# An attention stage on eight cores: score matrices and a transposed numerator in place of prefix sums of outer products

### What does this kernel compute?

```python
q = (elu(q) + 1) * scale;  k = elu(k) + 1          # x @ W_qkv.T, 16 heads of 8
num = (q @ k.T * causal) @ v + q @ S               # S, Z: sums of k v and of k over earlier tokens
den = (q @ k.T * causal).sum(-1) + q @ Z
x = layernorm(x + (num / max(den, 1e-6)) @ W_out.T)
scores = sigmoid(x @ gate_w.T)                     # top 8 of 64, within the best 4 groups
x = layernorm(x + sum_e rw[e] * (silu(x @ Wg[e].T) * (x @ Wu[e].T)) @ Wd[e].T + shared(x))
```

### Which lines change?

The features of keys and queries are computed transposed (features on the partitions, 256 tokens in the columns). The queries are masked into four copies, one for each head of a group, so that one product over 32 partitions gives the scores of four heads (128 by 512); there are four such groups (g) in each of the two tiles. Three groups of a tile are multiplied by the causal matrix on VectorE; the fourth is copied out by ScalarE and then masked by GpSimd. 16 products a tile, with values spread out block by block, give the numerator already transposed; the denominator goes a way of its own over running sums of keys. It is turned over by TensorE (the product with the identity), copied by ScalarE and multiplied in. Input comes in four transfers, and the transfers of the expert weights begin once the third of them has landed. GpSimd makes both parts of weight unit 0, ScalarE copies units 1 to 3 within the attention and the norm, and units 4 and 5 behind the router's sigmoid. Several small operands of the router (scores, masked scores, weights) and of the denominator lie in PSUM instead of SBUF.

The diff, cut to its core:

```diff
+        key_t, query_t, valb = bank[0][:, 0:OWN], bank[1][:, 0:OWN], bank[2][:, 0:OWN]
+        prekv = bank[7]
+        tokb = bank[1]
+        score = [[bank[b] for b in row] for row in ((3, 4, 5, 6), (0, 2, 3, 4))]
+        cumk = bank[1][:, 0:OWN]
+        dpre = [bank[1][:, OWN + HEADS * t:OWN + HEADS * t + HEADS] for t in range(TILES)]
+        dpres = bank[1][:, OWN:OWN + TILES * HEADS]
+        dtot = bank[1][:, OWN + TILES * HEADS:OWN + 2 * TILES * HEADS]
+        rden = bank[1][:, OWN + 2 * TILES * HEADS:OWN + 3 * TILES * HEADS]
+        state = [bank[7][:, SW * n:SW * n + SW] for n in range(2)]
+        states = bank[7][:, 0:2 * SW].rearrange("p (n k) -> p n k", n=2)
+        numt = [bank[5 + t][:, 0:P] for t in range(TILES)]
+        rdtb = bank[7][:, 0:OWN]
+        yb = [bank[0][:, 0:P], bank[2][:, 0:P]]
...
+        lgb = [bank[7][:, 0:NE], bank[2][:, 0:NE]]
+        scb = bank[7][:, OWN:OWN + TILES * NE].rearrange("p (t e) -> p t e", t=TILES)
+        rtb = bank[7][:, 0:OWN]
+        def scratch(lo, width):
+            return bank[2][:, lo:lo + width]
+        gleft = scratch(0, TILES * GROUPS)
+        masked = scratch(2 * TILES * GROUPS, TILES * NE).rearrange("p (t e) -> p t e", t=TILES)
+        wt = scratch(OWN, TILES * (NE + 1)).rearrange("p (t e) -> p t e", t=TILES)
...
-            sp.dma_start(in_kv[:, :], kv_in).then_inc(s_in_kv, 16)
-            sp.dma_start(in_q[:, :], q_in).then_inc(s_in_q, 16)
+            sp.dma_start(in_a[:, :], a_in).then_inc(s_in_a, 16)
+            sp.dma_start(in_b[:, :], b_in).then_inc(s_in_b, 16)
             sp.dma_start(in_const[:, :], const_in).then_inc(s_in_const, 16)
+            sp.dma_start(in_pre[:, :], pre_in).then_inc(s_in_pre, 16)
+            sp.wait_ge(s_in_const, 16)
...
+            G.memset(vx[:, :, :], 0.0).then_inc(s_zero, 1)
+            G.memset(pv[:, :, E:SW], 1.0).then_inc(s_zero, 1)
+            G.memset(ones[:, :], 1.0).then_inc(s_zero, 1)
+            def upper_weights(u):
+                pool.wait_ge(s_raw[u], 16)
+                G.tensor_copy(wh[:, u % W_SLOTS, :], raw[:, u % RAW_SLOTS, :]).then_inc(s_wh0, 1)
+            def causal_part(t):
+                pool.wait_ge(s_att_act, t + 1)
+                part = att[:, t, QUADS - 1, :].rearrange("p (h l) -> p h l", h=HQ)
+                G.affine_select(part, part, pattern=[[0, HQ], [1, P]], compare_op=ALU.is_ge, fill=0.0, base=0,
+                                channel_multiplier=-1).then_inc(s_att_pool, 1)
...
+            pool.wait_ge(s_qx, HQ)
+            upper_weights(0)
+            split_weights(0)
+            for t in range(TILES):
+                causal_part(t)
+            for u in range(1, UNITS):
                 split_weights(u)
...
+            act.wait_ge(s_key, 1)
+            S.activation(nk[:, :], key_t, ACT.Relu, scale=-1.0).then_inc(s_nk, 1)
+            act.wait_ge(s_nk, 1)
+            S.activation(ek[:, :], nk[:, :], ACT.Exp, scale=-1.0).then_inc(s_ek, 1)
+            act.wait_ge(s_query, 1)
+            S.activation(nq[:, :], query_t, ACT.Relu, scale=-1.0).then_inc(s_nq, 1)
+            act.wait_ge(s_nq, 1)
+            S.activation(eq[:, :], nq[:, :], ACT.Exp, scale=-1.0).then_inc(s_eq, 1)
+            act.wait_ge(s_val, 1)
+            for h in range(HQ):
+                S.activation(vx[:, :, (QW + HD) * h:(QW + HD) * h + HD],
+                             valb.rearrange("p (n h d) -> p n h d", h=HQ, d=HD)[:, :, h, :], ACT.Copy)\
+                    .then_inc(s_vx, 1)
             kv = prekv[:, :].rearrange("p (c k) -> p c k", c=PRE_TILES)
-            act.wait_ge(s_prekv, PRE_TILES)
-            S.activation(pex[:, :, :], kv[:, :, 0:E], ACT.Exp).then_inc(s_pexp, 1)
-            S.activation(pre[:, :, :], kv[:, :, 0:E], ACT.Relu).then_inc(s_pexp, 1)
-            for c in range(PRE_TILES):
-                S.activation(vaug[:, TILES + c, :, 0:HD],
-                             kv[:, c, E:2 * E].rearrange("p (h d) -> p h d", h=HEADS), ACT.Copy)\
-                    .then_inc(s_pvcopy, 1)
+            act.wait_ge(s_prekv, 1)
+            S.activation(npk[:, :, :], kv[:, :, 0:E], ACT.Relu, scale=-1.0).then_inc(s_npk, 1)
+            S.activation(pv[:, :, 0:E], kv[:, :, E:2 * E], ACT.Copy).then_inc(s_pv, 1)
+            act.wait_ge(s_npk, 1)
+            S.activation(epk[:, :, :], npk[:, :, :], ACT.Exp, scale=-1.0).then_inc(s_epk, 1)
+            act.wait_ge(s_tok, 1)
+            S.activation(tok[:, :, :, :].rearrange("p k t e -> p (k t e)"), tokb[:, :], ACT.Copy).then_inc(s_tokc, 1)
+            def scores_copy(t):
+                act.wait_ge(s_score, QUADS * t + QUADS)
+                S.activation(att[:, t, QUADS - 1, :], score[t][QUADS - 1][:, :], ACT.Copy, scale=SCALE)\
+                    .then_inc(s_att_act, 1)
+            scores_copy(0)
+            split(1)
+            scores_copy(1)
+            split(2)
+            act.wait_ge(s_rdt, 1)
+            S.activation(rdt[:, :], rdtb, ACT.Copy).then_inc(s_rdtc, 1)
...
+            split(3)
...
             table(3, ACT.Silu)
+            split(4)
+            split(5)
...
-            def denominator(t):
-                dve.wait_ge(s_nsum, t + 1)
-                V.tensor_scalar(den[:, t, :].unsqueeze(2), nsum[:, t, :, HD:HA], 1e-6, None, ALU.max)\
-                    .then_inc(s_den, 1)
-            def inverse(t):
-                dve.wait_ge(s_den, t + 1)
-                V.reciprocal(rden[:, t, :], den[:, t, :]).then_inc(s_rden, 1)
+            def masked_scores(t, g):
+                dve.wait_ge(s_score, QUADS * t + g + 1)
+                V.tensor_tensor(att[:, t, g, :].rearrange("p (h l) -> p h l", h=HQ),
+                                score[t][g][:, :].rearrange("p (h l) -> p h l", h=HQ),
+                                causal.unsqueeze(1).to_broadcast([P, HQ, P]), ALU.mult).then_inc(s_att, 1)
             def divide(t):
-                dve.wait_ge(s_rden, t + 1)
-                V.tensor_tensor(ao[:, t, :].rearrange("p (h d) -> p h d", h=HEADS), nsum[:, t, :, 0:HD],
-                                rden[:, t, :].unsqueeze(2).to_broadcast([P, HEADS, HD]), ALU.mult)\
-                    .then_inc(s_ao, 1)
+                dve.wait_ge(s_numt, t + 1)
+                dve.wait_ge(s_rdtc, 1)
+                V.tensor_tensor(aot[:, t, :], numt[t], rdt[:, P * t:P * t + P], ALU.mult).then_inc(s_ao, 1)
...
+            dve.wait_ge(s_ek, 1)
+            V.scalar_tensor_tensor(fk[:, :], key_t, 0.0, ek[:, :], ALU.max, ALU.add).then_inc(s_fk, 1)
+            dve.wait_ge(s_eq, 1)
+            V.scalar_tensor_tensor(fq[:, :], query_t, 0.0, eq[:, :], ALU.max, ALU.add).then_inc(s_fq, 1)
+            dve.wait_ge(s_fq, 1)
+            dve.wait_ge(s_in_b, 16)
+            for h in range(HQ):
+                V.tensor_scalar(qx[:, h, :], fq[:, :], hmask[:, h:h + 1], None, ALU.mult).then_inc(s_qx, 1)
+            dve.wait_ge(s_epk, 1)
+            dve.wait_ge(s_pv, 1)
+            V.scalar_tensor_tensor(pk[:, :, :], prekv[:, :].rearrange("p (c k) -> p c k", c=PRE_TILES)[:, :, 0:E], 0.0,
+                                   epk[:, :, :], ALU.max, ALU.add).then_inc(s_pk, 1)
             dve.wait_ge(s_in_const, 16)
-            V.scalar_tensor_tensor(pkey[:, :, :], pex[:, :, :], past, pre[:, :, :], ALU.min, ALU.add)\
-                .then_inc(s_pkey, 1)
-            times_q(1, 0)
-            total(0, 2)
-            times_q(1, 1)
-            masked_states()
-            times_q(1, 2)
-            total(1, 0)
-            with_state(0)
-            total(1, 1)
-            denominator(0)
-            total(1, 2)
-            inverse(0)
-            with_state(1)
+            masked_scores(0, 0)
+            masked_scores(0, 1)
+            dve.wait_ge(s_state, 1)
+            dve.wait_ge(s_in_pre, 16)
+            V.tensor_tensor(sm[:, :, :], states, bmask, ALU.mult).then_inc(s_sm, 1)
+            masked_scores(0, 2)
+            dve.wait_ge(s_dpre, 1)
+            V.tensor_tensor(prod[:, :, :].rearrange("p n d -> p (n d)"),
+                            cumk, tok[:, 1, :, :].rearrange("p t e -> p (t e)"), ALU.mult).then_inc(s_prod, 1)
+            dve.wait_ge(s_prod, 1)
+            V.tensor_reduce(dsum[:, :], prod[:, :, :], AX.X, ALU.add).then_inc(s_dsum, 1)
+            masked_scores(1, 0)
+            dve.wait_ge(s_dsum, 1)
+            V.tensor_tensor(dtot, dpres, dsum[:, :], ALU.add).then_inc(s_dtot, 1)
+            dve.wait_ge(s_dtot, 1)
+            V.tensor_scalar(dmax[:, :], dtot, 1e-6, None, ALU.max).then_inc(s_dmax, 1)
+            dve.wait_ge(s_dmax, 1)
+            V.reciprocal(rden, dmax[:, :]).then_inc(s_rden, 1)
+            dve.wait_ge(s_rden, 1)
+            V.tensor_copy(rdx[:, :, :], rden.unsqueeze(2).to_broadcast([P, TILES * HEADS, HD])).then_inc(s_rdx, 1)
+            masked_scores(1, 1)
+            masked_scores(1, 2)
             divide(0)
-            denominator(1)
-            inverse(1)
             divide(1)
...
```

(160 more changed lines are left out.)

250 lines of the change are left out of this document (64 added, 186 removed).

### What did one profiled run look like?

The page is one execution under the profiler, slowest core; times in us unless marked ns, Lnnn a source line. Parts: engine busy times, 40 slices in busy tenths (PEclk is TensorE's granted clock), DMA queues, the critical chain, the costliest instruction groups (busy, mean ns, idle before and its releaser), DMA issues.

```text
span 99.8 us, 1902 instructions; the slowest of 8 cores (95.0 to 99.8 us)
## 1 busy us (share of the span) xinstructions
PE 77.2 (77%) x503; PEld 67.7 (68%) x503; DVE 77.0 (77%) x152; ACT 55.7 (56%) x107; POOL 58.1 (58%) x45
## 2 busy tenths in 40 slices
PE   4964999902497899859976529479999999999930
PEld 1553576600355889749966529479999999999930
DVE  0088447999573849989999999998789898869452
ACT  4270009981128998428079533506888878557320
POOL 1056242899980099907859993704688888552300
PEclk9999999999556999999999975966999999999999
DMA  1979999627788106882410054000000000000001
GB/s 26 134 234 318 303 308 344 225 32 195 241 202 218 74 0 172 169 206 84 118 49 3 9 163 144 0 0 0 0 7 3 0 0 0 7 0 0 0 0 56
DMA packets 4186, 10.09 MB, mean 101 GB/s; under 512 B 464, under 2 KB 1104, under 8 KB 4176
## 3 DMA queue, kind: packets, MB, share of 16 engines
q1 hardware_dynamic: 4032, 9.91, 35.4%
q10 hardware_dynamic: 144, 0.07, 0.2%
HBM read 9.84 MB, written 0.13 MB: 100 GB/s over the span
## 4 chain that ended last, share of the span: by engine, by line
PE 48%; DVE 22%; issue 14%; DMA 7%; ACT 4%; DVEq 1%; SPq 1%; ACTq 0%
PE bank L848 11%; PE bank L852 10%; PE bank L849 10%; DMA in_const<-const_in 7%; PE bank L766 6%; DVE hlo L630 3%; DVE more L626 3%; PE bank L735 3%; DVE qs L626 2%; DVE den L509 2%; PE bank L889 2%; PE bank L752 2%; DVE ao L518 2%; ACT L322 1%; DVE choice L661 1%
## 5 line engine op out<-in xcount | busy, mean ns | idle before, releaser
L296 POOL TENSOR_TENSOR wl<-raw,wh 128x768 fp32r<-128x768 f32 x23 | 43.7, 1916 | 17.3 <-ACT wh L318 17.3
L848 PE MATMUL bank<-x1th,wh 128*128 128x256 f32 x92 | 26.9, 292 | 2.9 <-ACT qs L391 1.9
L849 PE MATMUL bank<-x1th,wl 128*128 128x256 f32 x92 | 26.4, 287 | 0.0
L852 PE MATMUL bank<-x1tl,wh 128*128 128x256 f32 x92 | 26.2, 285 | 0.0
L848 PEld LDWEIGHTS bank<-x1th,wh 128*128 128x128 f32 x92 | 18.0, 196 | 3.4 <-issue 3.3
L318 ACT ACTIVATE wh<-raw 128x768 fp32r<-128x768 f32 x23 | 18.7, 840 | 0.0
L849 PEld LDWEIGHTS bank<-x1th,wl 128*128 128x128 f32 x92 | 18.0, 196 | 0.0
L852 PEld LDWEIGHTS bank<-x1tl,wh 128*128 128x128 f32 x92 | 17.8, 194 | 0.0
L848 PE MATMUL bank<-hhi,wh 128*128 128x256 f32 x42 | 12.9, 307 | 4.6 <-DVE hlo L630 4.6
L852 PE MATMUL bank<-hlo,wh 128*128 128x256 f32 x42 | 12.6, 300 | 0.0
L849 PE MATMUL bank<-hhi,wl 128*128 128x256 f32 x42 | 12.6, 300 | 0.0
(11 more groups left out here) (122 smaller groups left out, 133.4 us busy)
## 6 DMA issues: line engine op xcount, KB each, us to landing
raw<-w_units SPq DMA_DIRECT2D x23, 384.0 KB, 4.7
in_const<-const_in SPq DMA_DIRECT2D x1, 329.0 KB, 6.6
in_kv<-kv_in SPq DMA_DIRECT2D x1, 192.0 KB, 2.6
in_q<-q_in SPq DMA_DIRECT2D x1, 128.0 KB, 2.3
in_router<-router_in SPq DMA_DIRECT2D x1, 128.0 KB, 8.2
out<-yo SPq DMA_DIRECT2D x1, 64.0 KB, 1.6
out<-yo ACTq DMA_DIRECT2D x1, 64.0 KB, 1.6
```

Of the source, the lines that this page charges most:

```text
L296: G.tensor_tensor(wl[:, u % W_SLOTS, :], raw[:, u % RAW_SLOTS, :], wh[:, u % W_SLOTS, :].bitcast(f32), ALU.subtract).then_inc(s_wl, 1)
L848: mm(dst, big, hi, start=start, stop=False, skip_group_check=True)
L849: mm(dst, small, hi, start=False, stop=False, skip_group_check=True)
L852: return mm(dst, big, lo, start=False, stop=stop, skip_group_check=True)
```

### How long did it take before?

| | before |
|---|---|
| time, median of 3 (lowest to highest) | 101.12 us (100.56 to 102.25) |
| span of the profiled execution, slowest core | 99.8 us (other cores 95.0 to 99.3) |
| PE busy | 77.2 us |
| DVE busy | 77.0 us |
| ACT busy | 55.7 us |
| POOL busy | 58.1 us |

### What was expected?

TensorE's columns, priced one behind another, were taken to bound the attention at 28 us, no gain by itself; 101.1 - 1 (transposes) - 2 (router) + 1.7 (copies) - 1 (overlap) - 0.5 (small steps) = 98.3 us, range 93.5 to 102.5.

### What happened to the run time?

The kernel now needs 3.6% less time.

The kernel after takes 97.19 us (median; 96.84 to 100.61), the kernel before 100.84 us beside it. In some executions of any kernel the cores of one die show a lower granted clock and run some per cent longer: the medians here include them, the ratios to the kernel before leave them out. The ratio is 0.964, with a 95% interval of 0.956 to 0.972: faster by 3.6%. The profiled execution has a span of 95.3 us where it was 99.8.

The account below looks back on a forecast made before the run.

Parts of the forecast that it names:

- 1 us off for the attention: Attention: 1 us less in the sum, for a partial overlap of the score products.
- other small steps: Small steps not named one by one: half a microsecond less in the sum.
- TensorE is through at 27.5 us, plus waits: no gain by itself: Attention: TensorE works from 3.8 to 27.5 us, plus about 0.5 us of waits: 28 us, no gain by itself.
- 11,900 columns: Attention: TensorE's fp32 columns, namely score and numerator products and about 3,700 others, at 3.6 or 1.7 ns each.
- 1,800 columns at the slow rate: Attention from 3.8 us on: 1,800 columns at 3.6 ns take 6.5 us, the rest at the fast rate 17.2 us.
- The overlap: Attention: score products on different quarters of the partitions may overlap, saving up to 3 us; 1 us was counted.
- 28.1 us: Attention's end in the kernel before: the second output, first part of the norm's input, read as coming at 28.1 us.
- VectorE's small end steps would go: Attention's end: two maxima over 16 columns (3.5 us) and two divisions (2.6 us) are taken off VectorE.
- Router steps in PSUM, 2 us less: Router, VectorE's chain: two steps of 1.22 and 1.26 us use PSUM and should take about 0.3 us: 2 us less.
- Two late weight copies, 1.7 us more: Ahead of the first silu, for which the router's chain waits: two weight copies of 0.84 us add 1.7 us.
- The rival, TensorE at the slow rate through the attention, 104 us: Attention: about 1.9 ns more for each of some 4,000 further columns, 104 us; slower by over 2% had 0.20.
- fillers and transposes behind the attention would be fast, 1 us less: Behind the attention: four fillers of 0.43 us each and the transposes may run at the fast rate, 1 us less.

### Why was the prediction right in its total and wrong in its parts?

The main cause of the measured gain of 3.65 us is where the router's small operands lie. With these operands alone put back from PSUM (the matrix products' memory) into SBUF, the changed kernel took 99.46 us instead of 97.19: 2.3 us more. Two router steps went from 0.30 and 0.28 us back to 1.51 and 1.25 us, and each of them ended together with one of GpSimd's weight splits of 1.8 us. The other 1.4 us are what is left of an attention that ends earlier, and they hang on the overlap of the score products: with that overlap gone the kernel took 101.32 us.

The new form of the attention was not needed for any of it. The old kernel with outer products and prefix sums, its small operands (attention sum and maximum, router scores, marks, masked scores and weights) in PSUM, took 94.56 us, a ratio to before of 0.938; the kernel with the change took 97.34 us on the same chip. That old kernel also takes two tiny router steps as reductions. They took 0.19 and 0.15 us in it, and 0.84 and 0.86 us as an addition and a copy when only the attention's sum and maximum were moved, so part of the 6% may be theirs; it was not measured apart. And the 2.8 us between the two kernels are mostly the change's late weight copies: with these moved ahead the new kernel took 94.82 us (on another chip), level with the old one. On the median core the old attention with moved operands even starts its last output product earlier (19.8 against 21.6 us, and 24.5 us in the kernel before).

- **Direction and total: right, and the total by luck.** 98.3 us was forecast, 97.2 measured, within the range. The forecast took 1 us off for the attention, 1 for fast transposes, 2 for the router and 0.5 for other small steps, and added 1.7 for weight copies. On the median core of the profiled executions the attention gave 2.9 us, the transposes 0.1 us; a term much too small met one that was too large, and the slowest cores added their own share.
- **"TensorE is through at 27.5 us, plus waits: no gain by itself": wrong, and this is the step that failed.** The second output came at 22.3 us. The forecast priced some 11,900 columns one behind another. The eight score products of 512 columns, for which 1.7 ns a column gives 7.0 us, took 2.2 us, and the 32 numerator products of 128 columns 4.8 us where the same price gives 7.0. It also put 1,800 columns at the slow rate; slow were the key, query and value products up to 7.2 us, 768 columns in 3.0 us, while the next 512 columns took 1.1 us. Taken over all 128 partitions instead of a quarter each, the score products took 7.2 us and the kernel 101.3 us: without their overlap the change is worth nothing. The overlap was named in the forecast with 3 us at most and 1 us in the sum; it was worth 5.0 us of TensorE's time and 4.1 us of the kernel's. The Trainium skill, page TensorEngine Tiling (Array Packing), section Key Properties, says that different tiles of the array can load weights and multiply at the same time; the 1.14 us for four products on four quarters against 3.67 us over all rows agrees with it.
- **The start that it was measured against: 28.1 us is the slowest core.** On the median core of the kernel before the attention ended 3.3 us earlier than that. Three of the eight cores, the slowest among them, took 3.8 to 4.2 us for the first causal products where the others took 2.17 us. So of the 5.9 us by which the attention ends earlier, 2.9 us are on the median core; the rest is a slow stretch of some cores. In the profiled execution of the kernel after none of the eight had one behind 7.2 us; the old kernel with its small operands moved still had it on two. The time counts the slowest core: the spans fell by 4.5 us on the slowest and by 2.8 us on the median core.
- **That VectorE's small end steps would go: right, but their cause was left out.** The forecast saw two maxima of 1.7 us over 16 columns and took them only as length to be removed. Left in place with operands in PSUM they take 0.18 us. The Trainium skill, page SBUF — State Buffer, section "SBUF: two separate sides", describes a port pair that VectorE and GpSimd take by exclusive lock for a whole instruction; on VectorE's side it is instructions in a mode with two ports, or with two inputs in SBUF, that want it. By that rule the maximum ends with GpSimd's split, and the trace agrees: 20.80 and 20.74 us.
- **Router steps in PSUM, 2 us less: right.** With those operands back in SBUF the kernel took 2.3 us more.
- **Two late weight copies, 1.7 us more: right in kind and in the chain, too small in the time.** From the first unit's product to the end of the first silu the kernel took 3.1 us before and 4.9 us after. Moved into ScalarE's gaps ahead of the norm, the copies gave back 2.4 us (94.82 us), of which the silu's 1.5 us show directly; where the other 0.9 us come from was not traced.
- **The rival, TensorE at the slow rate through the attention, 104 us: did not come.** From about 7.2 us on the products ran at the fast rate. That this stage can lose it is shown by the kernel whose score products all used the first quarter of the partitions: the granted clock fell to 0.50 and the time was 109.9 us.
- **That fillers and transposes behind the attention would be fast, 1 us less: wrong in size.** The granted clock is at full speed there in the profile after, but from the second output to the first unit's product it is 4.6 us after and 4.7 us before: 0.1 us of it reached that point.

Behind the router nothing is lost on the median core: from the transpose of the router's weights to the end it took 56.1 us before and 55.7 us after. On the slowest cores it is 56.2 us before and 57.5 us after. The last 30 us of TensorE work had a mean granted clock of 0.94 and 0.91 there; on the other cores of the kernel after it was 0.94 to 1.00. Why it differs from core to core was not tried.

The new attention also needs the four transfers and the held-back weight transfers; neither was undone by itself, so their share stays open, and with it whether the new order of transfers is what spared its cores the slow stretch.

### What carries over to other kernels?

A VectorE step of a few columns that takes over 1 us while GpSimd works may be held, not slow: look for GpSimd's instruction that ends with it, and try the step with an operand in PSUM before you rewrite the stage. Where products use 32 of the partitions, put them on different quarters side by side, and price four of them nearly as one: here four took 1.14 us on four quarters, and one took 0.92 us over all partitions. Work moved off an early stage must land in a gap: read what the next chain waits for before putting two copies in front of it. And read more than the slowest core before you price a stage: here 3 us of its attention were its own.

### What was not expected of the hardware?

- Products on one quarter of the partitions, one behind another for 3.8 us, were followed by a granted clock of 0.56 and then 0.50 with TensorE busy throughout; products over all partitions for 3.7 us in the same place were followed by 1.00. The difference in time was 8.6 us (109.9 against 101.3 us).
- The numerator products (128 partitions in, 32 columns of weights, 128 columns) ran at 2.39 us for 32 instructions, 0.075 us each, where 128 columns of the same type at 1.7 ns would be 0.11 us per instruction. No run took this apart.
- VectorE's reciprocal of 16 columns, from SBUF to SBUF, took 0.24 us beside GpSimd's split in the kernel before, while the maximum next to it took 1.7 us. A copy of 8 columns from SBUF to SBUF took 0.86 us beside a split, and 0.15 us when it was taken as a reduction. So not every step with SBUF operands is held.
- In the profiled execution of the kernel before, six instructions of causal products took 2.17 us on five cores, 3.87 and 3.80 us on two others, whose granted clock was 0.50 from 9 to 11 us, and 4.18 us on the slowest, whose granted clock is shown as 1.00 there. So a granted clock of 1.00 in the rows did not always go with the fast rate.
